# A graph-attention layer on one core: a ring of 20 adjacency tiles, x read back and added by VectorE, and the prologue in a new order

**Profiler page.** How to read it: one execution, slowest core, us unless ns; L and a number is a source line. 1 busy time by engine, 2 the same in 40 slices (tenths; PEclk the granted TensorE clock), 3 DMA queues, 4 the chain that set the end, 5 groups by cost and what they waited for, 6 DMA issues and landing times.

```text
span 206.9 us, 5892 instructions
## 1 busy us (share of the span) xinstructions
PE 195.0 (94%) x2251; PEld 179.0 (86%) x2251; DVE 191.8 (93%) x301; ACT 169.5 (82%) x273; POOL 18.7 (9%) x42
## 2 busy tenths in 40 slices
PE   6879899999999799999999999999999999999990
PEld 6769789999889699999999899999998999999980
DVE  1889999999999999999999799999996999999974
ACT  2367979999999889999565899999465999996652
POOL 1585012000000000001000000010000000010033
PEclk9999999999999999999999999999999999999997
DMA  6999977999999999999999999999999999997002
GB/s 149 370 418 418 419 291 253 389 392 399 415 420 412 420 416 422 416 418 416 329 401 419 417 420 420 420 420 373 360 418 419 420 421 420 420 418 195 1 0 103
DMA packets 20642, 74.83 MB, mean 362 GB/s; under 512 B 2436, under 2 KB 2704, under 8 KB 20368
## 3 DMA queue, kind: packets, MB, share of 16 engines
q1 hardware_dynamic: 19440, 69.74, 83.8%
q0 software_dynamic: 752, 4.73, 7.8%
q10 hardware_dynamic: 432, 0.13, 0.3%
HBM read 72.48 MB, written 3.68 MB: 368 GB/s over the span
## 4 chain that ended last, share of the span: by engine, by line
PE 66%; DVE 12%; DMA 9%; ACT 6%; issue 3%; POOL 2%; SPq 0%; DVEq 0%; POOLq 0%
PE ps L434 40%; PE ps L437 21%; DMA ring<-in_adjT 6%; DVE w L808 6%; PE ps L399 3%; ACT junk L557 3%; DMA xs<-in_x 3%; DVE gs L815 2%; POOL w L317 1%; ACT gs L547 1%; PE ps L362 1%; DVE acc L848 1%; ACT w L530 1%; PE ps L436 1%; DVE res L898 1%
## 5 line engine op out<-in xcount | busy, mean ns | idle before, releaser
L434 PE MATMUL ps<-gs,w 128*128 128x258 f16 x1024 | 173.7, 273 | 1.6 <-DVE acc L848 1.1
L437 PE MATMUL ps<-gs,w 128*128 128x129 f16 x1024 | 172.9, 220 | 0.0
L808 DVE SCALAR_TENSOR_TENSOR w<-cp,cqp,ring 128x1024 f32<-128x1024 f32 (+1 forms) x124 | 151.5, 1275 | 0.7 <-PE ps L437 0.5
L557 ACT ACTIVATE junk<-ring 128x2048 bf16<-128x2048 int32 x64 | 121.5, 1899 | 11.3 <-issue 10.0
L434 PEld LDWEIGHTS ps<-gs,w 128*128 128x128 f16 x1024 | 99.9, 98 | 15.7 <-DVE w L808 1.3
L437 PEld LDWEIGHTS ps<-gs,w 128*128 128x128 f16 x1024 | 100.0, 98 | 0.5
L332 POOL DMA_DIRECT2D out<-en x3 | 2.6, 879 | 147.4 <-DVEq L866 147.4
L557 ACT ACTIVATION_READ_ACCUMULATOR junk<-ring (+1 forms) x64 | 12.0, 187 | 0.0
L701 DVE BATCH_NORM_STATS2 bst<-xs 128x6 f32<-128x128 f32 x32 | 6.9, 277 | 4.7 <-DMA xs<-in_x 4.7
L547 ACT ACTIVATE gs<-hs,vf 128x129 f16<-128x129 f32 x32 | 11.2, 392 | 0.0
L815 DVE SCALAR_TENSOR_TENSOR gs<-hs,vf,gs 128x129 f16<-128x129 f32 x32 | 10.9, 344 | 0.0
(11 more groups left out here) (81 smaller groups left out, 73.3 us busy)
## 6 DMA issues: line engine op xcount, KB each, us to landing
ring<-in_adjT SPq DMA_DIRECT2D x128, 512.0 KB, 14.8
xs<-in_x SPq DMA_DIRECT2D x3, 512.0 KB, 6.4
cp<-c_scratch POOLq DMA_DIRECT2D x1, 1536.0 KB, 9.4
out<-in_x POOLq DMA_DIRECT2D x1, 1536.0 KB, 14.5
out<-en POOLq DMA_DIRECT2D x3, 512.0 KB, 8.5
xs<-in_x SPq DMA_DIRECT2D x2, 256.0 KB, 3.8
out<-res SPq DMA_DIRECT2D x2, 256.0 KB, 2.0
wT_sb<-in_wT ACTq DMA_DIRECT2D x1, 64.0 KB, 4.5
```

The lines of the kernel that those rows point to most:

```text
L434: nc.tensor.matmul(ps[:, i, 0:2 * D], hi, gs[:, jb, :], start=(jb == 0), stop=False)
L437: last = nc.tensor.matmul(ps[:, i, 0:D], lo, gs[:, jb, 0:D], start=False, stop=(jb == T - 1))
L557: nc.scalar.activation(junk[:, pair % 2, :, :], ring[:, k:k + 2, :], ACT.Square, bias=-0.5, accum_out=bits[:, bass.ds(s * (T // 2) + pair, ...
L808: nc.vector.scalar_tensor_tensor(w[:, jb % WR, :], cp[:, bass.ds(s * SC, SC)], cqp[:, jb, 1:2], ring[:, jb % R, :], ALU.max, ALU.mult).the ...
```

**Starting point.**

| what | value |
|---|---|
| time, median of three (lowest to highest) | 208.32 us (208.19 to 208.41) |
| the profiled execution: its own time, its span | 208.61 us, 206.9 us |
| TensorE matmul, busy | 195.0 us, 94% |
| VectorE, busy | 191.8 us, 93% |
| ScalarE, busy | 169.5 us, 82% |
| DMA | 74.83 MB, mean 362 GB/s |
| chain that ended last, by engine | PE 66%, DVE 12%, DMA 9%, ACT 6% |
| granted TensorE clock, mean | 0.993 |

**Reference program.**

```python
h = jnp.maximum(_layernorm(x, axis=-1), 0.0)        # x: 4096 x 128
h = h @ W; s1 = h @ a[:128, 0]; s2 = h @ a[128:, 0]
e = leaky_relu(s1[:, None] + s2[None, :], 0.2)
scores = jnp.where(adj > 0, e, NEG_INF)             # adj: 4096 x 4096, int32, 0 or 1
attention = jax.nn.softmax(scores, axis=1)
out = x + jax.nn.elu(attention @ h)
```

**Change tried.** The ring has 20 buffers; the last four lie in the space of x, which is free once the prologue has normalised it. x is not copied to the output any more: before each super-tile's output, its x is read into `res`, VectorE adds the ELU to it in one more instruction (after block 21 of the next super-tile), and a plain transfer stores it. `ADD_AT` for the third and fourth super-tile goes from 2 to 4. The first chunks of x are cut anew, and so are the units in which the variances are handled; GpSimd alone normalises the groups 4 and 5; the sum of `ysum` goes from VectorE to ScalarE, and the first check of the adjacency comes earlier. The loops over super-tiles on ScalarE and VectorE are written out.

```diff
...
     T = N // P
     GT = 4
     G = T // GT
-    CHUNK = (1, 1, 2, 2, 2)
+    CHUNK = (4, 4, 4, 4, 8, 8)
     C = len(CHUNK)
-    UNITS = ((0, 1), (1, 2), (2, 4), (4, 6), (6, 7), (7, 8))
+    UNITS = ((0, 1), (1, 2), (2, 3), (3, 4), (4, 6), (6, 8))
     ST = 8
     S = T // ST
     SC = ST * P
     SH = SC // 2
     HB = ST // 2
     QB = ST // 4
-    R = 16
+    R = 20
+    RX = 4
     WR = 8
     XN = 4
     D = F + 1
...
     FP16_TOP = 65000.0
     GB = 2
     GB0 = 4
-    LOW_AT = 3
+    LOW_AT = 4
     LAST = 4
-    LAST0 = 1
+    LAST0 = 2
     WARM = 30
-    WARM_TURN = (6, 14, 10)
+    WARM_TURN = (6, 14, 4)
 
     AHEAD = 8
 
-    COPY_AT, ELU_AT, ADD_AT, OUT_AT = 1, (9, 11, 13, 15), (2, 1, 2, 2), 20
+    COPY_AT, ELU_AT, ADD_AT, OUT_AT = 1, (9, 11, 13, 15), (2, 1, 4, 4), 20
     TINY = 2.0 ** -76
     MEAN = 2.0 ** -4
     TINY_BLOCK = T - LAST - 1
...
         rt = sb("rt", [P, ST])
         res = sb("res", [P, ST, F])
         en = sb("en", [P, ST, F])
+
+        late_slots = xs[:, :, :].rearrange("p (k t) f -> p k (t f)", k=RX).bitcast(i32)
+
+        def slots(n, k):
+
+            if n % R < R - RX:
+                return ring[:, n % R:n % R + k, :]
+            return late_slots[:, n % R - (R - RX):n % R - (R - RX) + k, :]
 
         c_rows = en[0:T - ST, 0, :]
         scratch = nc.dram_tensor("c_scratch", [T - ST, P], fp32)
...
         gen_res = sem("gen_res")
         gen_out = sem("gen_out")
 
-        DVE_TILES = [1, 1, 1, 1, 1, 1, 1, 3]
+        DVE_TILES = [1, 1, 1, 1, 0, 0, 1, 3]
         RUN_GROUPS = 3
 
         EARLY_BANKS, LATE_BANKS = (0, 1, 6, 7), ((2, 3), (4, 5))
...
         def _(sp):
             at = 0
             for c in range(C):
-                b = slice(at * GT, (at + CHUNK[c]) * GT)
+                b = slice(at, at + CHUNK[c])
                 sp.dma_start(xs[:, b, :], x_v[:, b, :]).then_inc(x_in[c], 16)
                 at += CHUNK[c]
 
...
 
                     sp.wait_ge(w_ready, n - R + 1)
                     sp.wait_ge(bits_ready, (n - R) // 2 + 1)
-                sp.dma_start(ring[:, n % R, :], adjT[n]).then_inc(adj_in[n % R], 16)
+                if n == R - RX:
+
+                    sp.wait_ge(xn_pool, G)
+                    sp.wait_ge(xn_dve, len([g for g in range(G) if DVE_TILES[g]]))
+                sp.dma_start(slots(n, 1), adjT[n].unsqueeze(1)).then_inc(adj_in[n % R], 16)
             for half in range(2):
 
                 sp.wait_ge(last_res, 2 * half + 2)
...
             pool.wait_ge(rows_out, 16)
             pool.dma_start(cp[:, SC:N], scratch[:, :].rearrange("t q -> (t q)").partition_broadcast(P)).then_inc(c_in, 16)
 
-            pool.dma_start(out_v[:, 0:(S - 1) * ST, :], x_v[:, 0:(S - 1) * ST, :]).then_inc(x_out, 16)
-            pool.wait_ge(x_out, 16)
+            pool.dma_start(xm[:, :, :], x_v[:, (S - 1) * ST:T, :]).then_inc(x_late, 16)
             for s in range(S - 1):
 
-                pool.wait_ge(elu_ready, s + 1)
-                pool.dma_start(out_v[:, s * ST:(s + 1) * ST, :], en[:, :, :], accum_op=ALU.add).then_inc(out_done, 16)
+                pool.dma_start(res[:, :, :], x_v[:, s * ST:(s + 1) * ST, :]).then_inc(x_back, 16)
+
+                pool.wait_ge(sum_ready, s + 1)
+                pool.dma_start(out_v[:, s * ST:(s + 1) * ST, :], res[:, :, :]).then_inc(out_done, 16)
 
                 pool.wait_ge(out_done, s * 16 + 16)
             pool.wait_ge(xm_ready, 1)
...
             def turn(g):
 
                 pe.wait_ge(xn_pool, g + 1)
-                pe.wait_ge(xn_dve, g + 1)
+                pe.wait_ge(xn_dve, len([k for k in range(g + 1) if DVE_TILES[k]]))
                 if g >= 2:
 
                     pe.wait_ge(yT_ready, g - 1)
...
             for g in range(G):
                 if g + 1 < G:
                     turn(g + 1)
+                if g == 3:
+
+                    pe.wait_ge(cq_ready, 1)
+                    c_wide(0)
+                    c_wide(1)
+                if g == LOW_AT:
+
+                    pe.wait_ge(low_ready, 1)
+                    pe.wait_ge(c_dve, 1)
+                    nc.tensor.transpose(ps[:, 7, 0:P], low[:, :].to_broadcast([P, P]), ident[:, :]).then_inc(low_turned, 1)
 
                 pe.wait_ge(yT_ready, g + 1)
 
...
                 last.then_inc(h_mm, 1)
                 if g == 1:
                     keep_warm(WARM_TURN[2])
-                if g == 2:
-
-                    pe.wait_ge(cq_ready, 1)
-                    c_wide(0)
-                    c_wide(1)
-                if g == LOW_AT:
-
-                    pe.wait_ge(low_ready, 1)
-                    pe.wait_ge(c_dve, 1)
-                    nc.tensor.transpose(ps[:, 7, 0:P], low[:, :].to_broadcast([P, P]),
-                                        ident[:, :]).then_inc(low_turned, 1)
 
             def products(s, first, jb, banks, ends=False):
                 if banks[0] == 0:
...
 
             def test_bits(s, pair, first):
 
-                for k in (2 * pair, 2 * pair + 1):
-                    act.wait_ge(adj_in[k % R], 16 * (s * (T // R) + (k // R + 1)))
+                n = s * T + 2 * pair
+                for k in (n, n + 1):
+                    act.wait_ge(adj_in[k % R], 16 * (k // R + 1))
                 if not (first and pair < 2):
 
                     act.wait_ge(bits_ready, s * (T // 2) + (pair - 1))
-                k = 2 * pair % R
-                nc.scalar.activation(junk[:, pair % 2, :, :], ring[:, k:k + 2, :], ACT.Square, bias=-0.5,
-                                     accum_out=bits[:, bass.ds(s * (T // 2) + pair, 1)]).then_inc(bits_ready, 1)
+                nc.scalar.activation(junk[:, pair % 2, :, :], slots(n, 2), ACT.Square, bias=-0.5,
+                                     accum_out=bits[:, s * (T // 2) + pair:s * (T // 2) + pair + 1]).then_inc(bits_ready, 1)
 
             deviations(0)
             deviations(1)
...
             rectify(1)
             read_h(0)
             deviations(3)
+            rectify(2)
+            deviations(4)
             read_h(1)
             act.wait_ge(h_act, 2)
             factors(slice(0, ST))
-            rectify(2)
-            deviations(4)
             rectify(3)
+            deviations(5)
             read_h(2)
-            deviations(5)
             rectify(4)
             act.wait_ge(c_turned, 1)
             nc.scalar.copy(cp[:, 0:SH], ps[:, 6, :]).then_inc(c_act, 1)
...
             act.wait_ge(consts_ready, 1)
             g_high(0)
             rectify(7)
+            read_h(5)
             g_high(1)
-            read_h(5)
             g_high(2)
             read_h(6)
             g_high(3)
+
+            act.wait_ge(yT_ready, G)
+            nc.scalar.activation(ysum_in[:, :], ysum[:, 0:G], ACT.Identity, accum_out=ysum[:, G:G + 1]).then_inc(ysum_sum, 1)
             read_h(7)
+            act.wait_ge(ysum_sum, 1)
+            nc.scalar.copy(square[:, :], ysum[:, G:G + 1].to_broadcast([P, P])).then_inc(ysum_ready, 1)
             act.wait_ge(h_act, G)
             factors(slice(ST, T))
             nc.scalar.activation(vf[:, RUN_GROUPS * GT:T], hs[:, RUN_GROUPS * GT:T, NS2], ACT.Exp, bias=bias_v[:, :],
                                  scale=-1.0).then_inc(v_ready, 1)
             g_high(4)
             g_high(5)
+            test_bits(0, 0, True)
 
             act.wait_ge(mean_mm, 1)
             nc.scalar.mul(mean_rows[:, 0:F], ps[:, 4, 0:F], MEAN).then_inc(mean_hi, 1)
...
                 if part == 0:
 
                     act.wait_ge(rt_ready, s + 1)
-                    act.wait_ge(out_done, s * 16)
+                    act.wait_ge(sum_ready, s)
                 if part == 2:
 
                     act.wait_ge(exp_ready, s + 1)
...
 
             def rounds(s, first):
                 for jb in range(T):
-                    if jb % 2 == 1:
+                    if jb % 2 == 1 and not (first and jb == 1):
                         test_bits(s, jb // 2, first)
                     if first and jb + AHEAD < T:
                         g_high(jb + AHEAD)
...
                         elu_part(s - 1, ELU_AT.index(jb))
 
             rounds(0, True)
-            with act.Fori(1, S) as s:
+            for s in range(1, S):
                 rounds(s, False)
 
             act.wait_ge(w_in, 32)
             act.wait_ge(mean_mm, 1)
             nc.scalar.activation(square[:, :], wT_sb[:, :], ACT.Square, accum_out=norm2[:, :]).then_inc(norm_ready, 1)
-            nc.scalar.activation(xm[:, :, :], xs[:, (S - 1) * ST:T, :], ACT.Identity, bias=-1.0).then_inc(xm_ready, 1)
+            act.wait_ge(x_late, 16)
+            nc.scalar.activation(xm[:, :, :], xm[:, :, :], ACT.Identity, bias=-1.0).then_inc(xm_ready, 1)
             act.wait_ge(acc_free, S)
-            act.wait_ge(out_done, 16 * (S - 1))
+            act.wait_ge(sum_ready, S - 1)
             for k in range(4 + 1):
                 if k < 4:
 
...
             nc.vector.tensor_scalar(ww[:, NS2:NS2 + 1], ps[:, 7, 1:2], -1.0, None, ALU.mult).then_inc(ww_ready, 1)
             shifts(1)
```

(64 more changed lines are left out.)

**Predicted.** The prediction took TensorE to bound the kernel from the second super-tile on, with VectorE setting the pace in the first. It summed 208.3 - 1.5 + 2.6 + 0.9 = 210.3 us, with a range of 207.4 to 211.6 us.

**Outcome.** New time over old: 1.0221, so slower.

| | kernel before | changed kernel |
|---|---|---|
| time, median of six (lowest to highest) | 208.39 us (208.19 to 208.5) | 212.96 us (211.92 to 214.22) |
| the profiled execution: its own time, its span | 208.61 us, 206.9 us | 212.26 us, 210.6 us |
| TensorE matmul, busy | 195.0 us | 195.2 us |
| DMA | 74.83 MB | 75.37 MB |

The ratio is 1.0221, with a 95% interval of 1.0183 to 1.026: slower, beyond the upper end of the range that was predicted (211.6 us). The interval lies wholly above 1, but it leaves open whether the loss is more than 2%. TensorE does the same work in the same busy time; what has grown is its standing, the time in which it runs nothing and waits.

The account below looks back on a forecast made before the run.

Parts of the forecast that it names:

- the stands: TensorE waiting for late `add_low`: 2.6 us where `add_low` would start at 116.4, and 0.9 us at the last boundary.
- the prologue's gain: Before and in the first super-tile: VectorE's savings come off the end, together 1.5 us.
- The direction: Whole kernel: slower, given a chance of 0.70, against 0.24 faster and 0.06 the same.
- an allowance: Prologue: 0.6 us estimated as saved on VectorE by the two ysum instructions and some waits for the variances.
- the shorter ring and the accumulating transfers: Kernel before: both cost nothing, as VectorE hardly waited for either, so no gain was counted.

**Why the prediction was wrong: the stands were right, the prologue's gain was not there, and the clock was not thought of.**

The prediction was 210.3 us (207.4 to 211.6), slower; measured were 212.96 us, 4.6 us more than before. The direction and the cause were right, the size was too small. Two terms of its sum failed: a gain of 1.5 us in the prologue that the runs don't show, and the clock, for which it had no term.

**The main cause of the slowdown is the place of `add_low`.** In the third and fourth super-tile VectorE makes five weight tiles before it adds the low part of the finished banks, instead of three, and TensorE may not start the super-tile before that. In the changed kernel TensorE stands 2.2 us for it at the second boundary and 1.1 at the third, where it stood under 0.1 before. Put back to three weight tiles, with all the rest of the change kept, the kernel took 208.60 us, a ratio of 1.0002 to the kernel before; moved to five in the kernel before, with nothing else changed, it took 210.94 us. VectorE had worked nearly without pause, so the addition looked dangerous by its busy share, but that share didn't decide: what decided was which of VectorE's instructions TensorE was waiting for.

**The step that forecast the two stands held.** With three more instructions of 1.22 us ahead of `add_low`, it put `add_low` at 116.4 us and the stands at 2.6 and 0.9 us, 3.5 together. Measured were 116.10 us, 2.2 and 1.1, together 3.3. In the timeline the mechanism of the second one shows too: the fifth weight tile waited 2.40 us for a buffer that TensorE frees in its last quarter. With the addition cut to 16 columns the standing fell by 1.0 us, all at the second boundary, so the addition shares in the loss only because it lies ahead of a late `add_low`; with `add_low` early it costs nothing, since VectorE then still waits 0.98 us for ScalarE.

**The step that failed is the gain of 1.5 us in the prologue.** The first super-tile ended 0.23 us later in the changed kernel's trace, and the kernel before with the new prologue alone took 208.68 us, a ratio of 1.0003 (0.9991 to 1.0015). A gain of 1.5 us expected and a loss of 0.2 us measured are 1.7 of the 2.7 us by which the sum fell short. Of the 1.5 us, 0.6 was an allowance that no row stood behind. The prediction counted what VectorE is spared (a wait for x, two tiles, two small instructions) as if VectorE set the pace there. It did from the first weight tile on (before the change it was busy for 51.15 us of the 51.31 from there to the second super-tile), but not ahead of it. The changed kernel's timelines of GpSimd, TensorE and VectorE show what it waited for:

```profile
12.60 1.35 POOL L335 TENSOR_SCALAR w<-xs,rstd,shift 128x128 f32<-128x128 f32 x3 [1.17 <-DVE shift L739]
15.14 5.43 POOL L335 TENSOR_SCALAR w<-xs,rstd,shift 128x128 f32<-128x128 f32 x12 [1.19 <-DVE shift L739]
```

```profile
16.94 0.66 PE L381 MATMUL ps<-ident,w 128*128 128x128 f32 x4 [1.39 <-POOL w L335]
17.43 1.04 PE L387 MATMUL ps<-ident,cqp 128*128 128x128 f32 x8
```

```profile
12.34 0.16 DVE L739 SCALAR_TENSOR_TENSOR shift<-mv,rstd 128x4 f32<-128x4 f32 x1 [1.05 <-ACT rstd L540]
...
18.51 0.69 DVE L795 COPY cp<-ps 128x512 f32<-128x512 f32 x1 [0.84 <-PE ps L387]
```

and the same place in the kernel before, GpSimd's tiles and TensorE's wide transposes:

```profile
11.16 7.50 POOL L317 TENSOR_SCALAR w<-xs,rstd,shift 128x128 f32<-128x128 f32 x16 [1.19 <-DVE shift L714]
```

```profile
16.70 1.04 PE L368 MATMUL ps<-ident,cqp 128*128 128x128 f32 x8
```

Before, GpSimd worked from 11.16 us on without a pause. Now it waits again, 1.19 us, for a shift (a term of the normalisation) from VectorE, which shortly before had waited 1.05 us for a reciprocal deviation from ScalarE. So it starts the fifth group, of which it now normalises all four tiles, some 0.45 us each, only at 15.14. TensorE waits 1.39 us for them, and only behind their transposes come the wide transposes (L387, at 17.43), which the change put there and which ran at 16.70 us before. VectorE waits 0.84 us for those. What VectorE saved came back as waits, and the first weight tile began at 20.40 us instead of 19.84. The two `ysum` instructions taken off VectorE behind it, 0.3 us of its time, made up for part of that. The kernel before with the new prologue alone shows the same waits in its trace, 1.19, 1.39 and 0.84 us. The chain is read from the traces, though; no run took the parts of the prologue one by one, so how much each of them costs stays open.

**What was missing altogether is the clock.** The sum of measured terms, 208.4 + 0.2 + 3.3, gives 211.9 us, which is the fastest of the six executions (211.92) and not their median. Of ten executions of the changed kernel, measured on two occasions, four had a mean granted clock of 0.984 to 0.987 and took 213.7 us on average; the other six, at 0.992 to 0.996, took 212.2 us, near that sum. 28 executions of the kernel before, and ten of the changed kernel with `add_low` put back, had 0.991 to 0.999. With the stand lengthened from 2.2 to 3.4 us, by one more weight tile, every one of four executions had 0.986 to 0.988. The profile of one shows the clock at 0.50 (1.2 GHz) for 3.2 us, from 1.0 us after TensorE had started again; that super-tile took 1.7 us longer. This shows that a stand at a boundary can lower the clock. That the four long executions of the changed kernel had their low stretch at the same place is likely, by the equal mean clock and the like cost, but it was not seen: both profiled executions of it kept the full clock. The Trainium skill, "TensorE: Matmul & The Clock Gate", section "Part 1: The HAM clock gate", says that a monitor sets the clock gate by how busy TensorE has been recently, between 1.2 and 2.4 GHz. The trace with the longer stand agrees, with 1.00 ahead of the stand and 0.50 behind it.

**The ring of 20 and the read-back moved nothing.** With them in and `add_low` early the time was that of the kernel before (ratio 1.0002), and so it was without them, with the new prologue alone (1.0003). The prediction's assumption that the shorter ring and the accumulating transfers had cost nothing held.

**What to carry to other kernels.**

When an engine does two jobs in one queue, and a faster engine waits for one of them, place that job by the moment at which its input is ready. Here two more weight tiles ahead of `add_low`, 2.4 us, cost 1.4 us of standing at the second boundary while VectorE still had some lead. With that lead used up by the addition one more tile cost its full 1.2 us (2.2 to 3.4 us). The addition itself, 1.2 us, cost nothing as long as `add_low` came after three tiles. Work taken off an engine counts only where that engine's own queue, and not a neighbour's, sets the next start; follow the chain of waits through the stage before crediting it. And add to a stand of TensorE what the clock may take behind it.

**What the runs showed of the hardware that was not expected.**

After a stand of 3.4 us the granted clock was 0.50 in the profile, for 3.2 us, in the middle of a kernel in which TensorE had been busy for all of the 42.6 us ahead of the stand. In two kernels whose longest stands were 1.2 and 1.4 us (the addition cut to 16 columns; `add_low` moved alone) no execution, of four each, had a mean clock under 0.993. The kernel with a stand of 2.2 us lies between: six of ten executions had a mean clock of 0.992 or more, four had 0.987 or less, though no profile caught the low stretch. Its times spread over 2.6 us (211.66 to 214.22), where ten executions of the kernel without the new stands spread over 0.6 us.

A spread alone is no sign of the clock, however: nine executions of the kernel before, on the second occasion, spread over 1.7 us (208.39 to 210.09) with a mean clock of 0.991 or more in all of them.
